# Decoder layer on eight cores: int4 weights turned in bf16, bias products with a stationary weight, and fillers ahead of the attention loop

**Profiler page.** One profiled execution on the slowest core, in us unless ns is written; L12 is line 12 of the kernel. 1 busy time (PEld: TensorE's weight loads), 2 busy tenths in 40 slices (PEclk: granted clock), 3 DMA queues, 4 the chain that ended last, 5 costly groups with the idle time before them and its releaser, 6 DMA issues. The chain is left out here.

```text
span 275.9 us, 3484 instructions; the slowest of 8 cores (271.9 to 275.9 us)
## 1 busy us (share of the span) xinstructions
PE 211.4 (77%) x1256; PEld 110.5 (40%) x1256; DVE 177.3 (64%) x340; ACT 127.0 (46%) x223; POOL 82.1 (30%) x84
## 2 busy tenths in 40 slices
PE   0007888638999899899999997738794799979790
PEld 0002133133234444444444553113343588839550
DVE  2745999695616468799788381796667244506764
ACT  0003535715137995759635559533151844411420
POOL 6350024243106027845356720042534000000001
PEclk9999979957569869999999999995999579999996
DMA  5999996700400204525125603000000002340002
GB/s 160 266 308 297 326 331 208 267 0 4 149 3 1 79 0 124 169 93 175 59 76 162 211 20 146 0 0 0 1 0 0 2 0 76 99 133 1 2 0 76
DMA packets 13609, 27.74 MB, mean 101 GB/s; under 512 B 1492, under 2 KB 4500, under 8 KB 13592
## 3 DMA queue, kind: packets, MB, share of 16 engines
q1 hardware_dynamic: 13592, 27.51, 31.4%
HBM read 24.86 MB, written 0.52 MB: 92 GB/s over the span
## 5 line engine op out<-in xcount | busy, mean ns | idle before, releaser
L455 DVE TENSOR_REDUCE neg_max<-banks 128x1 f32<-128x512 f32 x64 | 41.8, 682 | 16.4 <-PE banks L447 16.3
L492 ACT ACTIVATE probs<-banks 128x512 f32<-128x512 f32 x64 | 35.9, 599 | 25.4 <-PE banks L482 25.2
L447 PE MATMUL banks<-k_heads,q_heads 32*128 32x512 f32 x128 | 44.5, 702 | 3.3 <-DVE neg_max L455 2.1
L482 PE MATMUL banks<-q_heads,k_heads 32*128 32x256 f32 x256 | 40.9, 417 | 0.7 <-ACT probs L492 0.7
L566 POOL TENSOR_SCALAR f_raw<-f_raw,f_rec 128x1024 f32<-128x1024 f32 x24 | 28.7, 1204 | 14.2 <-DVE f_rec L561 14.2
L482 PEld LDWEIGHTS banks<-q_heads,k_heads 32*128 32x128 f32 x256 | 24.7, 191 | 6.6 <-ACT probs L492 2.3
L543 ACT ACTIVATE f_dump<-f_raw 128x1024 bf16<-128x1024 f32 x24 | 25.5, 1067 | 1.9 <-PEq L635 1.9
L974 POOL TENSOR_TENSOR rstd<-vare,half 128x1 f32<-128x1 f32 x6 | 3.3, 551 | 74.3 <-DVE vare L970 74.3
L505 PE MATMUL banks<-probs,v_st 128*32 128x256 f32 x256 | 21.1, 406 | 2.2 <-ACT pv_sb L513 1.4
L577 POOL TENSOR_SCALAR f_int_all<-f_raw 128x1024 bf16<-128x1024 f32 x16 | 16.7, 1044 | 20.5 <-DVE f_raw L572 20.5
L447 PEld LDWEIGHTS banks<-k_heads,q_heads 32*128 32x128 f32 x128 | 12.3, 196 | 16.9 <-DVE neg_max L455 8.3
(11 more groups left out here) (246 smaller groups left out, 388.3 us busy)
## 6 DMA issues: line engine op xcount, KB each, us to landing
f_raw<-in_ffn_dram SPq DMA_DIRECT2D x24, 512.0 KB, 4.7
f_raw<-f_raw SPq DMA_DIRECT2D x16, 128.0 KB
f_int_all<-in_xT_dram SPq DMA_DIRECT2D x4, 256.0 KB, 4.7
f_int_all<-in_q_dram SPq DMA_DIRECT2D x1, 1024.0 KB, 9.6
f_int_all<-in_qT_dram SPq DMA_DIRECT2D x1, 1024.0 KB, 13.3
f_int_all<-in_k_dram SPq DMA_DIRECT2D x1, 1024.0 KB, 14.2
f_int_all<-in_kT_dram SPq DMA_DIRECT2D x1, 1024.0 KB, 16.9
f_raw<-in_v_dram SPq DMA_DIRECT2D x1, 1024.0 KB, 11.2
```

What stands on the lines that cost most here:

```text
L447: pe.matmul(s_bank[m % 3], heads_of["q"][g % 4][row_tile(j), qt * P:(qt + 1) * P], heads_of["k"][g % 4][row_tile(j), :], start=True, stop= ...
L455: dve.tensor_reduce(neg_max[:, g % 2, at:at + 1], s_bank[m % 3], AX.X, ALU.max, negate=True).then_inc(E("max"), 1)
L482: return pe.matmul(st_bank[n % 3][:, a * TQ:(a + 1) * TQ], heads_of["k"][g % 4][row_tile(j), kt * P:(kt + 1) * P], heads_of["q"][g % 4][ro ...
L492: act.activation(probs[:, 2 * part:2 * part + 2, j, :], st_bank[n % 3].rearrange("p (a t) -> p a t", t=TQ), ACT.Exp).then_inc(E("exp"), 1)
```

**Old kernel.**

| what | before |
|---|---|
| median of 3 runs (lowest to highest) | 288.01 us (279.74 to 288.72) |
| the profiled execution's own time | 277.66 us |
| its span on the slowest core (all cores) | 275.9 us (271.9 to 275.9) |
| mean granted TensorE clock of the two dies | 0.899 and 0.908 |
| TensorE, VectorE, ScalarE, GpSimd busy | 77%, 64%, 46%, 30% |
| first exponential of the attention loop starts | 87.97 us |
| busy TensorE in 50 to 60 us | 3.46 us of 10 |

**Task.**

```python
def _quant_weight(w):                       # int4, one scale for each output channel
    s = jnp.max(jnp.abs(w), axis=-1, keepdims=True) / 7
    return jnp.clip(jnp.round(w / s), -8, 7) * s

def proj(w, b):                             # result, ch_bias: the input in chunks of 64 tokens
    return result @ _quant_weight(w).T + ch_bias @ w.T + b

Q, K, V = proj(q_weight, q_bias) * 16 ** -0.5, proj(k_weight, k_bias), proj(v_weight, v_bias)
probs = softmax(einsum('bqhd,bkhd->bhqk', Q, K))        # 32 heads of 16
ctx = einsum('bhqk,bkhd->bqhd', probs, V)
# the same chunked quantization of ctx, then proj(o_weight, o_bias)
x = layernorm(x + out)
x = layernorm(x + x @ softmax((ctx_1024 @ Wq.T + bq) @ (ctx_1024 @ Wk.T + bk).T).T)   # channels x channels
x = layernorm(x + h_bitlinear(silu(h_bitlinear(x, w_gate)) * h_bitlinear(x, w_up), w_down))
```

**Modification.**

- The row maximum of a weight now waits for the stored weight alone. ScalarE multiplies that weight by the scale of its row (one value for each partition) and adds the rounding constant; VectorE subtracts it into bf16 (`w_flat`); TensorE turns the result in bf16, 16 tiles of 128x128 for each weight; ScalarE and VectorE copy it to `w_int`. The row of scales, its broadcast product and GpSimd's product for v and o are gone.
- In the bias products the weight is the stationary operand, so that channels are on the partitions of the result (128 x 8 for each block) and 16 products with 8 columns replace 5 with 512. GpSimd alone splits the small result in three bf16 terms, and TensorE turns them.
- The second attention's energies, exponentials and division move from ahead of the loop into its steps, and the 16 fp32 transposes of its result move behind the loop, where 16 filler products stood. The v projection moves from step -5 to steps -2, -1, 1 and 2. The work on the o weight moves to steps 38 to 49.
- The o bias product is one block of 16 products behind the loop; before, only its last quarter stood there.
- 20 filler products (512 columns, bf16) are added: 6 ahead of each of the first q and k projections, 8 in the first steps of the ramp.
- Loads: the stored q and k weights first, the turned ones later.

```diff
         def dve_weight_scale(dve, i, w_raw):
...
-            dve.wait_ge(E(f"w_in_{w}"), 32)
+            dve.wait_ge(E(f"w_in_{w}"), 16)
...
+        def act_weight_round(act, i, w_raw, k):
             act.wait_ge(E("rs_done"), i + 1)
+            act.activation(w_raw[:, k, :], w_raw[:, k, :], ACT.Identity, bias=magic[:], scale=rs[:, i, k:k + 1]).then_inc(E("w_rounded"), 1)
+
+        def dve_weight_int(dve, i, w_raw):
+            dve.wait_ge(E("w_rounded"), KD * (i + 1))
...
+            dve.tensor_scalar(w_flat[:], w_raw, -MAGIC, None, ALU.add).then_inc(E("w_flat"), 1)
+
+        def pe_turn(pe, i, part, bank):
+            pe.wait_ge(E("w_flat"), i + 1)
+            for j in range(2):
+                for k in range(KD):
+                    last = pe.transpose(bank.bitcast(BF16)[:, j * D + k * P:j * D + (k + 1) * P],
+                                        w_flat[:, k, (2 * part + j) * P:(2 * part + j + 1) * P], identb[:])
+            last.then_inc(E("w_turned"), 1)
...
-        def dve_weight_scaled(dve, i, wT, row, out):
...
-            dve.tensor_tensor(out, wT, row.unsqueeze(1).to_broadcast([P, KD, D]), ALU.mult).then_inc(E("w_scaled"), 1)
...
-            for k in range(KD):
-                pe.matmul(bank[0:n, :], dec.bias[:, k, :], wT[:, k, :], start=k == 0, stop=False)
+            for j in range(KD):
+                for k in range(KD):
+                    last = pe.matmul(bank[:, j * n:(j + 1) * n], wT[:, k, j * P:(j + 1) * P], dec.bias[:, k, :], start=k == 0, stop=k == KD - 1)
...
+                    def warm(products, bank):
+                        for _ in range(products):
+                            pe.matmul(bank, identb[0:96, :], chunk_of[:], start=True, stop=True)
...
+                    for n in range(2):
+                        xqk_mm(n)
+                    pe_bias(pe, 1, x_dec, wT["k"], BIAS_BANKS[1])
+                    for part in range(2):
+                        pe_turn(pe, 0, part, TURN_BANKS[0][part])
+                    pe_bias_turn(pe, 0, BIAS_BANKS[0])
+                    warm(6, psum[5])
+                    e_mm(0)
                     pe_qk(pe, 0, 0, QK_BANK[0])
...
+                    for part in range(2):
+                        pe.wait_ge(E("w_int"), part + 1)
+                        pe_turn(pe, 1, part, TURN_BANKS[1][part])
+                    pe_bias_turn(pe, 1, BIAS_BANKS[1])
+                    warm(6, psum[5])
                     pe_qk(pe, 0, 1, QK_BANK[1])
+                    e_mm(1)
...
-                    pe.wait_ge(E("e_divided"), KD)
-                    for n in range(KD):
-                        for m in range(KD):
-                            last = pe.transpose(E_BANK[n][:, m * P:(m + 1) * P], e_attn[:, m, n * P:(n + 1) * P], identf[:])
-                        last.then_inc(E("attn_mm"), 1)
-
                     pe.wait_ge(E("y"), 2)
-                    pe.wait_ge(E("row_done"), 3)
...
                     for n in range(-AHEAD, STEPS + LAG + 9):
+                        if n == 0:
+                            pe.wait_ge(E("e_exp"), KD)
+                            pe.wait_ge(E("w_int"), 6)
...
+                        if -AHEAD <= n < -AHEAD + 2:
+                            warm(4, psum[5])
...
-                    pe_bias_o(pe, range(KD - 1))
...
                     c_dec.pe_red(pe, psum[0])
-                    pe_bias_o(pe, range(KD - 1, KD))
+                    pe_bias(pe, 3, c_dec, wT["o"], psum[2])
                     c_dec.pe_top(pe, psum[1])
-                    keep_clock(pe, 16, psum[3])
+                    pe.wait_ge(E("e_divided"), KD)
+                    for n in range(KD):
...
+                            last = pe.transpose(psum[(3, 6)[n % 2]][:, m * P:(m + 1) * P], e_attn[:, m, n * P:(n + 1) * P], identf[:])
```

More of the change, by code:

```diff
@@ new lines, in turned, with act_turned, dve_turned @@
+        def turned(bank):
+            return bank.bitcast(BF16)[:, 0:2 * D].rearrange("p (j o) -> p j o", j=2)
+        def act_turned(act, i, part, bank):
+            act.wait_ge(E("w_turned"), 2 * i + part + 1)
+            act.copy(w_int[WEIGHTS[i]][:, 2 * part:2 * part + 2, :], turned(bank)).then_inc(E("w_int"), 1)
+        def dve_turned(dve, i, part, bank):
+            dve.wait_ge(E("w_turned"), 2 * i + part + 1)
+            dve.tensor_copy(w_int[WEIGHTS[i]][:, 2 * part:2 * part + 2, :], turned(bank)).then_inc(E("w_int"), 1)
@@ new lines, in pe_bias, with dve_bias @@
+        def pe_bias(pe, i, dec, wT, bank):
+            n = dec.n
+            pe.wait_ge(E(f"w_in_{WEIGHTS[i]}"), 32)
+            pe.wait_ge(E(dec.ev("bias")), 1 if i < 3 else 2)
+            for j in range(KD):
+                for k in range(KD):
+                    last = pe.matmul(bank[:, j * n:(j + 1) * n], wT[:, k, j * P:(j + 1) * P], dec.bias[:, k, :], start=k == 0, stop=k == KD - 1)
+            last.then_inc(E("bias_mm"), 1)
+        def dve_bias(dve, i, n, bank):
+            dve.wait_ge(E("bias_mm"), i + 1)
+            dve.wait_ge(E("b_in"), 16)
+            dve.tensor_tensor(b_sum[:, i, :, 0:n], bank[:, 0:KD * n].rearrange("p (k c) -> p k c", c=n),
+                              b_col[:, i, :].unsqueeze(2).to_broadcast([P, KD, n]), ALU.add).then_inc(E("b_sum"), 1)
@@ new lines, in pool_split, with linked @@
+        def pool_split(pool, i, dec):
+            n = dec.n
+            total, rest = b_sum[:, i, :, 0:n], b_rest[:, i, :, 0:n]
+            terms = [b_terms[:, :, 32 * r:32 * r + n] for r in range(3)]
+            def linked(ins):
+                pool_steps[0] += 1
+                ins.then_inc(E("pool_step"), 1)
+                pool.wait_ge(E("pool_step"), pool_steps[0])
+            pool.wait_ge(E("b_sum"), i + 1)
+            pool.wait_ge(E("rs_done"), i + 1)
+            pool.wait_ge(E(dec.ev("rtb")), 1)
+            if i > 0:
+                pool.wait_ge(E("bias_T"), i)
+            linked(pool.tensor_tensor(total, total, rs[:, i, :].unsqueeze(2).to_broadcast([P, KD, n]), ALU.mult))
+            linked(pool.tensor_tensor(total, total, dec.rtb[:].unsqueeze(1).to_broadcast([P, KD, n]), ALU.mult))
+            linked(pool.tensor_copy(terms[0], total))
+            linked(pool.tensor_tensor(rest, total, terms[0], ALU.subtract))
+            linked(pool.tensor_copy(terms[1], rest))
+            pool.tensor_tensor(terms[2], rest, terms[1], ALU.subtract).then_inc(E("b_terms"), 1)
@@ new lines, in pe_bias_turn, with act_bias @@
+        def pe_bias_turn(pe, i, bank):
+            pe.wait_ge(E("b_terms"), i + 1)
+            for k in range(KD):
+                last = pe.transpose(bank.bitcast(BF16)[0:96, k * P:(k + 1) * P], b_terms[:, k, :], identb[:])
+            last.then_inc(E("bias_T"), 1)
+        def act_bias(act, i, bank):
+            act.wait_ge(E("bias_T"), i + 1)
+            act.copy(bias_parts[WEIGHTS[i]][:], bank.bitcast(BF16)[0:96, 0:D]).then_inc(E("bias_in"), 1)
+        pool_steps = [0]
+        e_attn = keep("e_attn", [P, KD, S])
@@ L577, in pool_int @@
                 pool.tensor_scalar(f_int_all[:, p, :], f_raw[:, p % RING, :], 1.0, -MAGIC, ALU.mult, ALU.add).then_inc(E("f_int"), 1)
[L579 to L587, removed]
             def sp_piece(sp, p):
@@ L645, in _ @@
                     sp.dma_start(levels[:], io["levels"]).then_inc(E("levels_in"), 16)
+                    load_raw("q")
                     sp.dma_start(parity[:], io["parity"]).then_inc(E("parity_in"), 16)
[L647 to L651 removed]
+                    sp.dma_start(b_col[:], io["biases"]).then_inc(E("b_in"), 16)
+                    load_raw("k")
+                    load_turned("q")
                     for i, name in enumerate(("xWq", "xWk")):
@@ L656, in _ @@
                     sp.dma_start(feat, io["ctxT"].rearrange("(k p) t -> p k t", p=P)).then_inc(E("xw_in"), 16)
-                    load_w("v")
+                    load_turned("k")
+                    load_raw("v")
+                    load_turned("v")
                     for p in range(RING - 2):
                         sp_piece(sp, p)
+                    sp.dma_start(gather[:], io["gather"]).then_inc(E("gather_in"), 16)
+                    sp.wait_ge(E("w_flat"), 2)
+                    load_raw("o")
                     sp.dma_start(had[:], io["had"]).then_inc(E("const_in"), 16)
                     sp.dma_start(h16[:], io["I8_h16"]).then_inc(E("const_in"), 16)
-                    sp.dma_start(gather[:], io["gather"]).then_inc(E("const_in"), 16)
-                    sp.wait_ge(E("w_int"), 2)
-                    load_w("o")
-                    sp.wait_ge(E("w_int"), 3)
-                    for p in range(RING - 2, RING):
-                        sp_piece(sp, p)
                     for n in range(-AHEAD, STEPS + LAG + 9):
@@ L671, in _ @@
                             sp_nm(sp, n // 8 + 1)
-                        if n == W_O_AT:
-                            sp.wait_ge(E("w_scaled"), len(WEIGHTS))
+                        if n == W_V_AT + 3:
+                            sp.wait_ge(E("w_flat"), 3)
```

(149 more changed lines are left out.)

244 lines of the change are left out of this document (67 added, 177 removed).

**After the run.** Slower: a run takes 2.2% more time than it did.

The changed kernel is slower: 284.88 us median of 4 runs (284.70 to 285.69), and its ratio to the kernel before is 1.022, with a 95% interval of 1.016 to 1.028. That it is slower is clear; whether by more than 2% is not. The profiled execution took 284.84 us, its slowest core 283.0 us.

A forecast was written before the change was run, and what follows sets the result against it. Bound by a serial start, first scores waiting for the second attention's result: 13 us earlier scores and a 2 us shorter ramp make 15, less 3 in the loop and 2 behind, 10 off 277.66 to 279.74: 268 us, range 260 to 277.

The forecast's parts named there:

- The first scores start 13 us earlier, near 50 us: At the start: scores no longer wait for the second attention's division and transposes, so they begin near 50 us, 13 us earlier.
- The ramp gets about 2 us shorter, on a busier TensorE: First scores to first exponential: takes in energies, exponentials, v's turning, loses GpSimd's product and o scales; about 2 us shorter.
- 3 us are given back in the loop: In the attention loop: the division and the o weight's work on VectorE and ScalarE cost 3 us.
- 2 us are given back behind the loop, for a block of about 3 us: Behind the loop: 16 fp32 products, about 3 us, ahead of the maximum's broadcast replace 0.95 us, costing 2 us.
- The transposes moved behind the loop fit into idle time: Behind the loop: the second attention's moved transposes fit into TensorE's idle time before 187.08 us, in the profile before.
- The way to the other side: Ramp and loop bound by VectorE and ScalarE: moved work returns, 13 us there, 4 behind; near 282 us; chance 0.04.

**Why the prediction was wrong.**

The forecast was 268 us, 10 us faster; measured were 284.88 us and a ratio of 1.022 (1.016 to 1.028), 2.2% slower. The scores start 11.1 us earlier, and three stretches take back more than that: the ramp from the first scores to the first exponential (7.5 us longer), the attention loop (6.7) and the stretch between the reduction of ctx's maximum and its broadcast (5.9). The main cause is the work that the change puts on TensorE in front of things that wait for it. Most of the forecast's miss is the ramp: TensorE sets its pace in both kernels, and its busy time there grew from 22.9 to 30.2 us. The place that is best shown by itself is the o bias behind the loop. The change puts all 16 products, which are 32 matmul instructions, between the transpose of ctx's maximum and its broadcast, where VectorE can do nothing without the broadcast. They take 6.92 us there on the slowest core, and the stretch from the reduction to the maximum read grew from 1.7 to 7.6 us on the median core. With three quarters of them moved into TensorE's idle time ahead of it, and nothing else changed, that stretch fell to 2.4 us and the kernel took 280.40 us.

Point by point:

- *The first scores start 13 us earlier, near 50 us.* Nearly so: 11.1 us, at 50.66 us on the median core. The wait for the second attention's softmax was real, and with it gone the scores follow the k heads.
- *The ramp gets about 2 us shorter, on a busier TensorE.* This step failed most: it got 7.5 us longer (24.2 to 31.8). A busier TensorE was counted as a gain, where TensorE was the engine that the ramp waits for (busy 22.9 of 24.0 us before). The sum gave no price to what the change puts there: the v bias (3.69 us), which stood ahead of the first scores before, 8 fillers (1.90 us), two of the energy products (4.2 us) and the turning of v (1.06 us). In return about half of the v projection moved behind the first exponential. Leaving out 24 of the v bias's 32 instructions and the 8 fillers made the ramp 4.1 us shorter. The lower of the clock's two levels (1.2 and 2.4 GHz) is a large part of either ramp, but not of their difference: the mean granted clock is 0.75 before and 0.73 after. On the slowest core TensorE is busy all the time from 52 to 60 us, and the granted clock goes from 1.00 to 0.50 behind the v bias, so that one energy product takes 2.08 us instead of 1.02. With wide bf16 products in the place of 24 of the v bias's 32 instructions, a core that kept 1.00 needed 24.8 us for the ramp, one at a mean of 0.78 needed 31.1. The Trainium skill, page "TensorE: Matmul & The Clock Gate", section "What's actually happening", describes the clock as throttled by default and released by recent activity. The trace agrees behind the loop, where the clock falls in 4.84 us of idle TensorE; in the ramp it falls with TensorE busy all along, so instructions back to back are no surety against it.
- *3 us are given back in the loop.* It was 6.7: 0.8 up to step 38 and 5.9 behind it. The o weight's row maximum is one VectorE instruction of 2.28 us between two maxima of scores; ScalarE waits 2.62 us for its result with an exponential behind it, and both scores and exponentials look only two tiles ahead. With the maximum over an eighth of the columns the loop behind step 38 lost 3.1 us instead of 5.9. The division, which the prediction feared too, was cheap: 1.67 us for four instructions (482 ns each), where it had been 5.91 us (1538 ns each).
- *2 us are given back behind the loop, for a block of about 3 us.* The mechanism was named and its size was off. The price was taken from the rate of the fp32 transposes, 3.7 us for 16, rounded down. It was 6.92 us: 32 instructions, one after the other at 0.216 us at the lower clock; at the full clock, where 24 of them moved ahead took 2.74 us, 32 would take about 3.65 us by my estimate. The time goes with the weight loads, which are busy for 6.90 of the 6.92 us, 332 ns for each, with 4 columns moved behind it. The Trainium skill, page "TensorE: Matmul & The Clock Gate", section "LDWEIGHTS (loading the stationary operand)", says that the load goes by the stationary operand's columns. The trace agrees: at the full clock the v bias's loads take 190 ns and those of the scores, of 32 rows but 128 columns too, 184 ns. Against that, 2.3 us came back further on: from the maximum read to the first o projection it is 6.8 us instead of 9.1 on the median core. VectorE's own part of the bias split (0.68 us) shrank to 0.17, and its work no longer runs beside GpSimd's wide part. All in all 3.8 us were given back behind the loop.
- *The transposes moved behind the loop fit into idle time.* They did: TensorE was through with them at 189.4 us, before the first o projection at 192.94.
- *The way to the other side*, with all moved work coming back in the ramp and the loop (13 us) and behind it (4 us), near 282 us, came near in its sizes (14.2 and 3.8 us). Its reason, steps bound by VectorE and ScalarE, holds for the stall in the loop; in the ramp it was TensorE, so its nearness is in part luck. It was given a chance of 0.04.

So the loss against the kernel before is accounted for: with three quarters of the o bias ahead of the loop's end and the o weight's maximum over an eighth of its columns, the median core's span is 274.65 us, against 274.25 before. The gain at the start went into the ramp, where the work of TensorE and its clock both count and were not taken apart further. What the other 3.1 us in the loop are stays open, and so does what makes the clock fall in the ramp, as it fell too with only 8 instructions of the v bias left.

**What to carry to other kernels.**

An earlier start is worth only what the pipeline behind it can use: find the engine that paces the ramp, and price on it all the work that moves in. Before a product is turned so that the weight is stationary, price it by its weight loads at the lower clock, and don't set it between a small reduction and its broadcast. In a loop with two tiles of look-ahead, an instruction three times as long as its neighbours stalls everyone, so cutting it in pieces is worth a try; no run here did.

**What the runs showed that was not expected.**

- The narrow fp32 products held TensorE busy and were still followed by the lower clock: 0.96 from 56 to 58 us while they ran, 0.50 from 58 to 70 us. It isn't shown that their width is the reason, as the kernel before, with products of 512 columns, kept TensorE busy from 70 to 78 us and was granted 0.50 there. Windows of the changed kernel, core 2 (us, then busy us and instructions of TensorE, its weight loads, VectorE, ScalarE and GpSimd, granted clock, DMA share, GB/s), and then of the kernel before, core 5:

```profile
54.00:56.00 2.00, 2.00 (x19) 1.86 (x17) 0.02 (x1) 0.28 (x1) 0.00 (x0) 1.00 0.00 0
56.00:58.00 2.00, 2.00 (x19) 2.00 (x18) 0.00 (x0) 0.00 (x0) 0.00 (x0) 0.96 0.00 0
58.00:60.00 2.00, 2.00 (x7) 0.51 (x6) 0.00 (x0) 0.00 (x0) 0.00 (x0) 0.50 0.00 0
60.00:62.00 2.00, 1.23 (x5) 0.50 (x2) 1.87 (x4) 0.00 (x0) 0.78 (x4) 0.50 0.00 0
62.00:64.00 2.00, 2.00 (x4) 0.61 (x3) 1.73 (x4) 0.78 (x2) 0.62 (x3) 0.50 0.00 0
...
70.00:74.00 4.00, 4.00 (x11) 1.09 (x9) 3.16 (x5) 0.24 (x1) 0.27 (x1) 0.50 0.28 72
74.00:78.00 4.00, 4.00 (x11) 0.98 (x8) 1.51 (x3) 1.09 (x2) 0.76 (x1) 0.50 0.48 190
```

- An instruction of the same division took 1538 ns beside a wide GpSimd product (4.52 of the 5.91 us) and 482 ns without one; no run took the product away alone. The scaling of ctx, four instructions of VectorE, fell from 2.40 to 1.45 us when GpSimd's 4x512 split beside it shrank to 128x16.
- At the very start the granted clock reads 1.00, yet the 32 instructions of the q bias take 6.96 us, 0.217 each, as those at 0.50 behind the loop do. So the column is not to be trusted at the start of this trace.
- With 24 of the v bias's instructions replaced by wide products the cores of one execution differed by 12.7 us (271.8 us at a mean clock of 0.922, 284.5 at 0.874); a gain on the median core need not show in the time of the slowest.
